# One-hot tables of the slot stage stored as pairs of edge columns instead of groups of fourteen

## The chip, the cores and the metric

One Trainium2 chip, one core of it. The metric is the device time of one execution in microseconds (us), as the median of several runs. The trace is of one profiled execution.

## The reference

The program computes one graph layer over 6250 nodes of 256 features, and then a mixture of experts:

```python
xn = _layernorm(x)
x = x + gnn(xn, W, edges) + linear_attention(xn)      # 100000 edges, 8 heads
# mixture of experts, top 2 of 8, hidden size 1024
logits = xt @ Wr + br
top_p, top_idx = top_k(softmax(logits), 2)
weights = top_p / top_p.sum(-1)
h = gelu(einsum('end,edh->enh', xe, W1) + b1)
y = einsum('enh,ehd->end', h, W2) + b2
out = (weights * y_of_the_two_picked_experts).sum(1)
x = x + out
```

Only the last part matters here. Each of the 6250 tokens picks two experts. The kernel sorts the picks into slots, 128 to a tile and 105 tiles in all (ST), so that every tile belongs to one expert.

## The kernel before

The work runs in stages one after the other: the edges are sorted and their degrees counted while the projections run (to about 360 us), the rows are gathered, summed and mixed with the attention (to about 1460 us), the router (L1529 to L1551) gives the logits, the picks are ranked into slots (to about 1545 us), the **slot tables** say which token stands in which slot, and from there to the end one tile after the other goes through its expert (L1586 to L1642).

The change lies in the slot tables. There are PICKS = 98 columns of picks (49 tiles of nodes, two picks each), every column with 128 picks, one for each partition. A pick's slot number is split into its place in the tile (0 to 127, `slot_at`) and its tile (0 to 104, `slot_tile`). For each column TensorE multiplies two one-hot matrices, the one of places (128 by 128) as the stationary operand and the one of tiles (128 by 210: 105 columns weighted with the column's number and 105 with the node's place in its tile) as the moving operand, and adds all 98 products in one PSUM tile. What comes out is the slot table: the pick in each slot.

The columns go in seven groups of PC = 14, and the buffers of a group alternate between two. The order of each engine is written out by hand, and semaphores tie them together:

- VectorE (`slot_digits`, L1056 to L1066, called seven times at L1068) waits for `pc_used` of the group before the last (L1059), compares the digits with the places (L1060) and with the tiles (L1061), drains and reports `pc_ready` (L1063), then multiplies the tile one-hots by the column's number (L1064), drains and reports `pc_ready` again. Ahead of the first group stands the table of digits `pc_digits` (L1050), a copy of 0 to 127, each repeated. `tensor_tensor` is written through the helper `tt`, so that its records have the line L562; `tensor_scalar` through `ts`, L565.
- ScalarE (L1335 to L1339) waits for the first `pc_ready` of a group and writes the other half of the moving operand, the tile one-hots scaled by the node's place; its helper has the line L1171. It reports `pc_rows`.
- TensorE (L1571 to L1576) waits for both, multiplies the fourteen columns of the group (L1575), and reports `pc_used`. One product with zeros opens the sum (L1570) and one closes it (L1577), which reports `tokens_ps`. Two transposes of the gates follow (L1580).
- VectorE then makes the token of each slot out of the sum (L1076 to L1086) and reports `slots_ready`; GpSimd, which has waited for it (L539), gathers the tokens' rows (L525) and TensorE transposes them (L1594) and begins the first product of an expert (L1606). The gates are copied out (L1094), which lets SyncE write them and the residual sums to memory (L430 to L435).
- SyncE loads the weights of the first four tiles as soon as the expert of every tile is known (L416, L428, L426).

Before the change the one-hots of a group are stored with the fourteen edge columns innermost: the operand of one product, `pc_at[g % 2][:, :, c]`, reads one element of two bytes out of every fourteen. VectorE's operations run over them in that order, rows of fourteen neighbouring elements at a time.

Of the kernel before, what the change touches and what calls it, by code (L numbers as in the profile page):

```python
# [14 lines left out]
F32, BF16, I32, I16 = mybir.dt.float32, mybir.dt.bfloat16, mybir.dt.int32, mybir.dt.int16  # L15
ALU = mybir.AluOpType
# [3 lines left out]
P = 128  # L20
# [43 lines left out]
ST = (N_NODES * TOPK - E) // P + E  # L64
# [4 lines left out]
PC = 14  # L69
# [40 lines left out]
def when(eng, tick, sem, value):  # L110

    if not isinstance(value, int):
        eng.wait_ge(sem, value)
        eng.sem_inc(tick, 1)
    elif value > 0:
        eng.wait_ge(sem, value)
# [13 lines left out]
def gps_layer(nc, x, src, dst, src_rest, dst_rest, gnn_w, wq, bq, wkv, bkv, wo, bo,  # L133
              wr, br, ln_gT, ln_bT, w1, b1, w2, b2, out):
    ctx = ExitStack()
    with ctx:
        def sb(name, words, dt=F32):
            return ctx.enter_context(nc.sbuf_tensor(name, [P, words], dt))

        def sem(name):  # L140
            return ctx.enter_context(nc.semaphore(name))
# [14 lines left out]
        W1A = sb("W1A", E * KD * H)  # L156
# [4 lines left out]
        BIG = sb("BIG", 5650)  # L161
        S1, S2 = KD * NT * P, NT * D

        def piece(area, at, n, dt=F32):

            words = n if dt in (F32, I32) else (n + 1) // 2
            ap = area[:, at:at + words]
            return ap if dt == F32 else ap.bitcast(dt)

        def grid(area, at, a, b, dt=F32):  # L170
            return piece(area, at, a * b, dt).rearrange("p (a b) -> p a b", b=b)

        ident, iota, tri, ones = (CONST[:, k * P:(k + 1) * P] for k in range(4))
        acc = grid(ACC, 0, NT + 1, D)

        def small(k, n=NT, dt=F32):
            return piece(SMALL, 50 * k, n, dt)

        rstd, nmr, mask, dinv, junk = (small(k) for k in range(5))
        gate0, gate1 = small(5), small(6)  # L180

        bqc, pcol = small(9, KD), piece(SMALL, 452, 1)
        g_s, b_s = grid(SMALL, 454, KD, E), grid(SMALL, 470, KD, E)
        col = [small(k, 50) for k in range(10, 24)]
# [69 lines left out]
        NE = NT * E  # L254
        R0 = KD * H * 4 + E * D
# [7 lines left out]
        exp_tot, exp_tiles, exp_base, slot_e, exp_i = (piece(BIG, 4592 + 16 * k, E) for k in range(5))  # L263
        expI = piece(BIG, 4680, E, I32)

        pc_digits = grid(BIG, 0, P, PC, BF16)
        pc_at = [grid(BIG, 896 * (1 + s), P, PC, BF16) for s in range(2)]
        pc_tile = [grid(BIG, 2688 + 736 * s, ST, PC, BF16) for s in range(2)]
        pc_tokens = [grid(W1A, R0 + 8 * NE + 1472 * s, 2 * ST, PC, BF16) for s in range(2)]
        slotI, digitI = piece(BIG, 4900, PICKS, I32), piece(BIG, 5000, PICKS, I32)  # L270
        slot_at, slot_tile, pick_col = (piece(BIG, 5100 + 50 * k, PICKS, BF16) for k in range(3))
        row_1, dump_pick = piece(BIG, 5250, 1), piece(BIG, 5252, 1)
# [22 lines left out]
        B = [ctx.enter_context(nc.psum_tensor(f"B{k}", [P, 512], F32)) for k in range(8)]  # L295
# [36 lines left out]
        res_ready, pc_rows = sem("res_ready"), sem("pc_rows")  # L332
# [225 lines left out]
        def _(dve):  # L558
            ch = Chain(dve, dve_steps)

            def tt(o, a, b, op):
                return dve.tensor_tensor(o, a, b, op)  # L562

            def ts(o, a, s1, op0, s2=None, op1=ALU.bypass):
                return dve.tensor_scalar(o, a, s1, s2, op0, op1)  # L565
# [167 lines left out]
            def sort_within(levels, at):  # L733
                for m in levels:
                    opposed_blocks(m, keys[at], keys[1 - at])
                    at = 1 - at
                    at = clean(m - 1, at)
                return at

            def clean(bits, at):  # L740
                for k in reversed(range(bits)):
                    half_cleaner(1 << k, keys[at], keys[1 - at])
                    at = 1 - at
                return at

            def compare_lanes(k, at, sign):

                assert at == SWAP_FROM[k]
                dve.sem_inc(swap_ready, 1)
                onehots(k, k % 2)  # L750
                for there in (swap_in, swap_in_2):
                    dve.wait_ge(there, 16 * sum(P // (2 * a) for a in SWAPS[0:k + 1]))
                dve.scalar_tensor_tensor(out=keys[1 - at], in0=swapped, scalar=-1.0, in1=keys[at], op0=ALU.mult, op1=ALU.min)
                dve.drain()
                if sign is not None:
                    ts(keys[1 - at], keys[1 - at], sign, ALU.mult)
                    dve.drain()
                return 1 - at

            ch.link(dve.tensor_copy(B[7][:, 0:P], iota))  # L760
            at = sort_within(range(1, 5), 0)
# [15 lines left out]
            at = sort_within(range(5, 11), at)  # L777
            at = compare_lanes(0, at, sg0)
            at = clean(10, at)
            at = compare_lanes(1, at, sg01)  # L780
            at = compare_lanes(2, at, None)
            at = clean(10, at)
# [264 lines left out]
            ch.sync()  # L1047
            dve.sem_inc(zero_ready, 1)
            ch.add(ts(digitI, slotI, P - 1, ALU.bitwise_and))
            ch.add(dve.tensor_copy(pc_digits, iota.unsqueeze(2).to_broadcast([P, P, PC])))  # L1050
            ch.sync()
            ch.link(dve.tensor_copy(slot_at, digitI))
            ch.link(ts(digitI, slotI, 7, ALU.logical_shift_right))
# [1 line left out]

            def slot_digits(g, s):  # L1056
                def cols(a, rows):
                    return a[:, bass.ds(g * PC, PC)].unsqueeze(1).to_broadcast([P, rows, PC])
                when(dve, tk_v, pc_used, g - 1)  # L1059
                tt(pc_at[s], pc_digits, cols(slot_at, P), ALU.is_equal)  # L1060
                tt(pc_tile[s], pc_digits[:, 0:ST, :], cols(slot_tile, ST), ALU.is_equal)  # L1061
                dve.drain()
                dve.sem_inc(pc_ready, 1)  # L1063
                tt(pc_tokens[s][:, 0:ST, :], pc_tile[s], cols(pick_col, ST), ALU.mult)  # L1064
                dve.drain()
                dve.sem_inc(pc_ready, 1)  # L1066

            for g in range(PICKS // PC):  # L1068
                slot_digits(g, g % 2)
# [97 lines left out]
        def _(act):  # L1167
            ch = Chain(act, act_steps)

            def cp(o, i, fn=ACT.Copy, **kw):  # L1170
                return nc.scalar.activation(o, i, fn, **kw)  # L1171
# [157 lines left out]
            for t in range(NT):  # L1329
                last = cp(acc[:, t, :], acc[:, t, :], scale=dinv[:, t:t + 1])  # L1330
# [4 lines left out]
            for g in range(PICKS // PC):  # L1335
                act.wait_ge(pc_ready, 2 * g + 1)
                if g >= 2:
                    act.wait_ge(pc_used, g - 1)
                cp(pc_tokens[g % 2][:, ST:2 * ST, :], pc_tile[g % 2], scale=row_1).then_inc(pc_rows, 1)  # L1339
            act.wait_ge(lnb_in, 48)  # L1340
            act.wait_ge(slot_e_in, 16)

# [19 lines left out]
        def _(pe):  # L1362
            mm = nc.tensor.matmul
# [207 lines left out]
            for g in range(PICKS // PC):  # L1571
                pe.wait_ge(pc_ready, 2 * g + 2)
                pe.wait_ge(pc_rows, g + 1)
                for c in range(PC):
                    last = mm(B[5][:, 0:2 * ST], pc_at[g % 2][:, :, c], pc_tokens[g % 2][:, :, c], start=False, stop=False)  # L1575
                last.then_inc(pc_used, 1)  # L1576
            mm(B[5][:, 0:2 * ST], zero_row[:, 0:P], zero_row[:, 0:2 * ST], start=False, stop=True).then_inc(tokens_ps, 1)  # L1577
            pe.wait_ge(gates_ready, 1)
            for c, gate in enumerate((gate0, gate1)):
                last = nc.tensor.transpose(B[6][0:NT, c * P:(c + 1) * P], gate, ident)  # L1580
# [52 lines left out]
            for e in range(E):  # L1633
                last = mm(B[5][:, 2 * e:2 * e + 2], reached[:, e, :], ones_2, start=True, stop=True)
# [36 lines left out]
```

## Time and profile before

| | |
|---|---|
| Median of 3 runs | 2377.87 us (2377.55 to 2380.19) |
| Profiled execution, span from first to last instruction | 2376.8 us |
| TensorE busy | 2121.1 us, 89% |
| VectorE, ScalarE, GpSimd busy | 1228.3, 1154.7, 1366.4 us |
| Mean granted TensorE clock | 0.967 of full speed |
| The 98 products of the slot tables | 1548.39 to 1585.79 us |

The profile gives the span of the profiled execution, from its first to its last instruction, and no other time of it; 1.07 us lie between this span and the median of the runs. Busy times add up the records of an engine.
### The profile page before, as it was taken

The page shows a single profiled execution, that of the slowest core. Times are in us where ns is not written, and L with a number is a line of the kernel's source. Part 1 is how long each engine was busy: PE and PEld are TensorE (multiplying, and loading weights), DVE is VectorE, ACT ScalarE, POOL GpSimd, SP SyncE. Part 2 cuts the span into 40 slices and gives each one's busy share as a digit, 9 for nine tenths or more (in the row PEclk, how much of TensorE's full clock was granted, in tenths as well). Part 3 has the DMA queues.
Part 4 walks back from the last instruction along what each step waited for, and adds up shares of the span by engine and source line. Part 5 has one row for each costly group of instructions (what it writes and reads, how often), then busy time and mean ns, then how long its engine had stood idle before and what let it go on. Part 6 is the DMA issues. An engine that isn't in the chain of part 4 may idle for free.

```text
span 2376.8 us, 50764 instructions
## 1 busy us (share of the span) xinstructions
PE 2121.1 (89%) x11974; PEld 1685.4 (71%) x11975; DVE 1228.3 (52%) x2165; ACT 1154.7 (49%) x2830; POOL 1366.4 (57%) x1380
## 2 busy tenths in 40 slices
PE   2999887889988888888989996689999999999997
PEld 1666555766666666666666674348999999999997
DVE  8998996555655655565655667442222222222221
ACT  3564335666666666666666665822322233222332
POOL 3424774777777777777777773014444544444443
PEclk9999888999999999999999999859999999999999
DMA  4000005333333333333333342647666666666663
GB/s 153 1 9 20 5 4 160 104 106 104 105 105 105 106 104 106 104 106 104 106 104 103 104 123 83 223 152 210 181 186 181 177 180 181 187 180 177 179 181 76
DMA packets 135355, 290.30 MB, mean 122 GB/s; under 512 B 28452, under 2 KB 76768, under 8 KB 135171
## 3 DMA queue, kind: packets, MB, share of 16 engines
q0 software_dynamic: 68736, 140.65, 23.6%
q1 hardware_dynamic: 66563, 149.00, 19.2%
q8 instruction: 23, 0.38, 0.1%
q14 instruction: 33, 0.27, 0.0%
HBM read 253.61 MB, written 34.37 MB: 121 GB/s over the span
## 4 chain that ended last, share of the span: by engine, by line
PE 54%; DVEq 12%; DVE 11%; issue 11%; POOL 9%; DMA 2%; ACT 0%; POOLq 0%; SPq 0%; ACTq 0%
PE B L1502 16%; PE B L1606 16%; PE B L1615 15%; POOL edge_rows L503 5%; DVE ACC L562 5%; POOL BIG L516 4%; DVEq L899 4%; DVEq L891 2%; DVEq L731 2%; PE B L1475 2%; PE B L1575 2%; DVE W2A L562 1%; DVE BIG L562 1%; DVEq L898 1%; PE B L1594 1%
## 5 line engine op out<-in xcount | busy, mean ns | idle before, releaser
L516 POOL DMA_INDIRECT BIG<-table,W2A x848 | 801.7, 945 | 279.1 <-issue 226.6
L562 DVE TENSOR_TENSOR ACC<-ACC,B 128x512 f32 x848 | 582.9, 687 | 397.2 <-PE B L1502 290.9
L1171 ACT ACTIVATE BIG<-B,SMALL 128x128 f32<-128x128 f32 (+1 forms) x889 | 250.4, 387 | 531.4 <-PE B L1606 531.4
L1502 PE MATMUL B<-BIG,W2A 128*128 128x256 f32 x1696 | 418.2, 390 | 74.9 <-DVE ACC L562 60.0
L1502 PE MATMUL B<-BIG 128*128 128x256 f32 x1696 | 415.7, 389 | 36.9 <-DVE ACC L562 19.2
L1502 PEld LDWEIGHTS B<-BIG,W2A 128*128 128x128 f32 x1696 | 290.6, 189 | 178.8 <-issue 153.1
L1502 PEld LDWEIGHTS B<-BIG 128*128 128x128 f32 x1696 | 298.6, 190 | 145.8 <-issue 105.1
L1606 PEld LDWEIGHTS B<-BIG,W1A 128*128 128x128 f32 x3360 | 393.4, 193 | 10.1 <-DVE BIG L565 2.6
L1606 PE MATMUL B<-BIG,W1A 128*128 128x128 f32 x3360 | 394.3, 276 | 3.8 <-DVE BIG L565 3.8
L1615 PE MATMUL B<-W2A,BIG 128*128 x1680 | 381.9, 381 | 1.8 <-issue 1.1
L536 POOL DMA_INDIRECT out_dram<-BIG,SMALL x105 | 170.5, 1623 | 342.4 <-DVE BIG L565 324.7
L1615 PEld LDWEIGHTS B<-W2A,BIG 128*128 128x128 f32 x1680 | 312.2, 191 | 40.9 <-issue 2.5
L1171 ACT ACTIVATE W2A<-W2A 128x256 f32<-128x256 f32 x424 | 180.7, 496 | 199.1 <-PE B L1502 199.1
L1171 ACT ACTIVATE BIG<-W2A 128x256 f32<-128x256 f32 x424 | 180.8, 497 | 172.0 <-PE B L1502 172.0
L565 DVE TENSOR_SCALAR BIG<-B,SMALL 128x128 f32<-128x128 f32 x210 | 76.5, 406 | 289.4 <-PE B L1594 287.4
L562 DVE TENSOR_TENSOR BIG<-B,W1A 128x256 f32<-128x256 f32 x105 | 44.6, 425 | 270.0 <-PE B L1615 269.7
L503 POOL DMA_INDIRECT edge_rows<-BIG x128 | 124.5, 973 | 60.8 <-issue 41.4
L562 DVE TENSOR_TENSOR W1A<-W2A,B 128x2048 bf16<-128x2048 f32 (+1 forms) x98 | 151.8, 1621 | 13.8 <-PE B L1426 13.5
L1171 ACT ACTIVATE BIG<-B 128x256 f32<-128x256 f32 (+1 forms) x172 | 65.2, 408 | 168.4 <-PE B L1386 135.5
L525 POOL DMA_INDIRECT BIG<-token_x,SMALL x53 | 50.5, 952 | 148.7 <-DVEq L1086 132.8
L1171 ACT ACTIVATE BIG<-BIG,CONST 128x1024 f32<-128x1024 f32 x106 | 121.8, 1150 | 7.8
L1171 ACT ACTIVATE W2A<-W2A,CONST 128x1024 f32<-128x1024 f32 x106 | 121.7, 1149 | 7.8
(250 smaller groups left out, 1949.5 us busy)
## 6 DMA issues: line engine op xcount, KB each, us to landing
W1A<-in_w SPq DMA_DIRECT2D x105, 1024.0 KB
BIG<-table,W2A POOLq DMA_INDIRECT x848
W2A<-in_w SPq DMA_DIRECT2D x1, 8192.0 KB, 27.7
token_x<-BIG SPq DMA_DIRECT2D x24, 256.0 KB, 2.1
out_dram<-ACC SPq DMA_DIRECT2D x1, 6144.0 KB
W2A<-in_x SPq DMA_DIRECT2D x1, 3584.0 KB, 13.4
table<-ACC SPq DMA_DIRECT2D x2, 1792.0 KB, 9.9
W2A<-in_x SPq DMA_DIRECT2D x1, 2560.0 KB
```

The source lines that it names most:

```text
L503: pool.indirect_dma_start(edge_rows, bass.IndirectOffsetOnAxis(ap=row_all[:, r:r + 1], axis=0), keysI[0][:, ROW * r:ROW * (r + 1)], None). ...
L516: pool.indirect_dma_start(G[h][:, u, :], None, table, bass.IndirectOffsetOnAxis(ap=dst_T[:, c:c + 1], axis=0)).then_inc(gath[h][u // 2], 16)
L525: pool.indirect_dma_start(x_in[t % 4], None, token_x, bass.IndirectOffsetOnAxis(ap=slot_token[:, t:t + 1], axis=0)).then_inc(xs_in[t % 4], 16)
L536: pool.indirect_dma_start(out, bass.IndirectOffsetOnAxis(ap=slot_row[:, t:t + 1], axis=0), y_out[t % 2], None, compute_op=ALU.add).then_in ...
L562: return dve.tensor_tensor(o, a, b, op)
L565: return dve.tensor_scalar(o, a, s1, s2, op0, op1)
L731: dve.drain()
L899: dve.drain()
L1171: return nc.scalar.activation(o, i, fn, **kw)
L1502: last = mm(B[u][:, k * D:(k + 1) * D], OH[h % 2][:, u, k * P:(k + 1) * P], G[h][:, u, :], start=True, stop=True)
L1606: last = mm(B[2 * s + c // 4][:, c % 4 * P:(c % 4 + 1) * P], w1_buf[s4][:, k, c * P:(c + 1) * P], x_inT[s][:, k, :], start=k == 0, stop=k ...
L1615: last = mm(B[7][:, 0:D], hidT[s][:, k, :], W2A[:, bass.ds(e * (KH * D) + k * D, D)], start=k == 0, stop=k == KH - 1)
```

## The change

The fourteen edge columns of a group are stored as seven pairs. A pair holds the one-hots of two columns interleaved, so that one column's elements are two elements apart. The table of digits holds each digit twice instead of fourteen times, and VectorE's operations read it anew for each of the seven pairs. Sizes of the group's buffers, the number of instructions, the waits and the data stay as they were; the table of digits shrinks from 1792 to 256 elements.

```diff
+        def edge_pairs(area, at, edges, digits):
+            return piece(area, at, edges * digits, BF16).rearrange("p (b d two) -> p b d two", d=digits, two=2)
...
-        pc_digits = grid(BIG, 0, P, PC, BF16)
-        pc_at = [grid(BIG, 896 * (1 + s), P, PC, BF16) for s in range(2)]
-        pc_tile = [grid(BIG, 2688 + 736 * s, ST, PC, BF16) for s in range(2)]
-        pc_tokens = [grid(W1A, R0 + 8 * NE + 1472 * s, 2 * ST, PC, BF16) for s in range(2)]
+        pc_digits = piece(BIG, 0, 2 * P, BF16).rearrange("p (d two) -> p d two", two=2)
+        pc_at = [edge_pairs(BIG, 896 * (1 + s), PC, P) for s in range(2)]
+        pc_tile = [edge_pairs(BIG, 2688 + 736 * s, PC, ST) for s in range(2)]
+        pc_tokens = [edge_pairs(W1A, R0 + 8 * NE + 1472 * s, PC, 2 * ST) for s in range(2)]
...
-            ch.add(dve.tensor_copy(pc_digits, iota.unsqueeze(2).to_broadcast([P, P, PC])))
+            ch.add(dve.tensor_copy(pc_digits, iota.unsqueeze(2).to_broadcast([P, P, 2])))
...
             def slot_digits(g, s):
                 def cols(a, rows):
-                    return a[:, bass.ds(g * PC, PC)].unsqueeze(1).to_broadcast([P, rows, PC])
+                    return a[:, bass.ds(g * PC, PC)].rearrange("p (b two) -> p b two", two=2).unsqueeze(2).to_broadcast([P, PC // 2, rows, 2])
+
+                def digits(rows):
+                    return pc_digits[:, 0:rows, :].unsqueeze(1).to_broadcast([P, PC // 2, rows, 2])
                 when(dve, tk_v, pc_used, g - 1)
-                tt(pc_at[s], pc_digits, cols(slot_at, P), ALU.is_equal)
-                tt(pc_tile[s], pc_digits[:, 0:ST, :], cols(slot_tile, ST), ALU.is_equal)
+                tt(pc_at[s], digits(P), cols(slot_at, P), ALU.is_equal)
+                tt(pc_tile[s], digits(ST), cols(slot_tile, ST), ALU.is_equal)
                 dve.drain()
                 dve.sem_inc(pc_ready, 1)
-                tt(pc_tokens[s][:, 0:ST, :], pc_tile[s], cols(pick_col, ST), ALU.mult)
+                tt(pc_tokens[s][:, :, 0:ST, :], pc_tile[s], cols(pick_col, ST), ALU.mult)
...
-                cp(pc_tokens[g % 2][:, ST:2 * ST, :], pc_tile[g % 2], scale=row_1).then_inc(pc_rows, 1)
+                cp(pc_tokens[g % 2][:, :, ST:2 * ST, :], pc_tile[g % 2], scale=row_1).then_inc(pc_rows, 1)
...
-                    last = mm(B[5][:, 0:2 * ST], pc_at[g % 2][:, :, c], pc_tokens[g % 2][:, :, c], start=False, stop=False)
+                    last = mm(B[5][:, 0:2 * ST], pc_at[g % 2][:, c // 2, :, c % 2], pc_tokens[g % 2][:, c // 2, :, c % 2], start=False, stop=False)
```

## Rows read from the trace of the kernel before

**Rows 1.** The chain that ended last, 1542 to 1594 us: start us, us, what.
```profile
1542.96 1.01 DVE BIG L1050
...
1544.74 1.09 DVE BIG L562
1545.83 0.87 DVEq L1062
1546.71 0.02 issue
1546.73 1.53 ACT W1A L1171
1548.26 0.14 issue
1548.39 37.40 PE B L1575 x98
1585.79 0.29 PE B L1577
...
1593.37 0.80 PE B L1606 x2
```

**Rows 2.** The 98 products (L1575), and the product with zeros (L1570): durations in ns.
```profile
L1575 PEld LDWEIGHTS B<-W1A,BIG x98: 138/141/164, 1548.4 to 1584.9; 128*128 128x128 bf16 x98
L1575 PE MATMUL B<-W1A,BIG x98: 551/559/566, 1548.4 to 1585.2; 128*128 128x210 bf16 x98
...
L1570 PE MATMUL B<-BIG x1: 352/352/352, 1542.7 to 1542.7; 1*128 1x210 bf16 x1
```

**Rows 3.** VectorE in order of time, by form: start, us, engine, line, operation.
```profile
1547.83 1.93 DVE L562 TENSOR_TENSOR BIG<-BIG 128x1792 bf16<-128x1792 bf16 x2
...
1553.92 1.93 DVE L562 TENSOR_TENSOR BIG<-BIG 128x1792 bf16<-128x1792 bf16 x2 [3.12 <-PE B L1575]
```

**Rows 4.** Groups of VectorE instructions by form, 1540 to 1592 us: busy us, mean ns.
```profile
L562 DVE TENSOR_TENSOR BIG<-BIG 128x1792 bf16<-128x1792 bf16 x7 | 7.6, 1093 | 12.7 <-PE B L1575 12.5
L562 DVE TENSOR_TENSOR W1A<-BIG 128x1470 bf16<-128x1470 bf16 x7 | 6.5, 924 | 0.8
L562 DVE TENSOR_TENSOR BIG<-BIG 128x1470 bf16<-128x1470 bf16 x7 | 6.4, 917 | 0.0
L1050 DVE CAST BIG<-CONST 128x1792 bf16<-128x1792 f32 x1 | 1.1, 1085 | 0.0
...
L1085 DVE CAST SMALL<-BIG 128x105 int32<-128x105 f32 x1 | 0.2, 216 | 0.0
```

**Rows 5.** Engine busy time and granted clock (PEclk) in five stretches.
```profile
1519.00:1521.00 2.00, 0.00 (x0) 0.00 (x0) 1.82 (x4) 2.00 (x6) 0.00 (x0) 1.00 1.07 375
...
1523.00:1525.00 2.00, 0.00 (x0) 0.00 (x0) 1.90 (x4) 2.00 (x7) 0.00 (x0) 0.50 1.10 347
...
300.00:360.00 60.00, 50.05 (x454) 34.55 (x454) 56.59 (x38) 19.66 (x66) 43.38 (x46) 0.86 0.04 4
...
1548.39:1585.79 37.40, 37.40 (x99) 13.84 (x99) 17.41 (x21) 9.13 (x6) 0.00 (x0) 0.50 0.30 113
1593.00:1600.00 7.00, 6.00 (x34) 5.76 (x34) 0.76 (x3) 0.71 (x1) 4.29 (x5) 0.68 1.06 364
```

**Rows 6.** TensorE in order of time in two stretches at full clock.
```profile
341.81 0.58 PE L1426 MATMUL B<-W1A 128*128 128x49 bf16 x16
342.23 1.11 PE L1392 MATMUL B<-BIG 128*128 128x256 f32 x4
...
1614.78 3.81 PE L1606 MATMUL B<-BIG,W1A 128*128 128x128 f32 x32 [1.81 <-DVE BIG L565]
1618.43 0.38 PE L1594 MATMUL B<-CONST,SMALL 128*128 128x128 f32 x2
```

**Rows 7.** Records of L1426 (341.5 to 342.4 us) and L1384 (150 to 180 us).
```profile
L1426 PE MATMUL B<-W1A x16: 183/185/187, 341.8 to 342.2; 128*128 128x49 bf16 x16
L1426 PEld LDWEIGHTS B<-W1A x15: 95/96/98, 341.8 to 342.2; 128*128 128x128 bf16 x15
...
L1384 PE MATMUL B<-W1A x6: 384/384/385, 152.3 to 179.4; 3*128 3x512 bf16 x6
```

**Rows 8.** VectorE by form, 180 to 360 us: one-hots with an operand in PSUM.
```profile
L562 DVE TENSOR_TENSOR W1A<-W2A,B 128x2048 bf16<-128x2048 f32 x44 | 100.3, 2280 | 10.3 <-PE B L1426 10.3
L562 DVE TENSOR_TENSOR W1A<-W2A,B 128x784 bf16<-128x784 f32 x44 | 42.3, 961 | 0.0
```

**Rows 9.** The loads of the first four expert weights: SyncE's issue, and the DMA.
```profile
1551.42 4.30 SPq L426 DMA_DIRECT2D W1A<-in_w  x4
...
1560.00:1565.00 5.00, 5.00 (x14) 1.84 (x13) 2.53 (x4) 1.52 (x1) 0.00 (x0) 0.50 0.68 271
1565.00:1570.00 5.00, 5.00 (x14) 1.84 (x13) 2.53 (x4) 1.52 (x1) 0.00 (x0) 0.50 0.00 0
```

## The prediction

> **What bounds the kernel now.** I read the chain that ended last first. The slot tables are one link of it, nearly unbroken: VectorE makes the first group's one-hots, ScalarE the other half of the moving operand, and then TensorE alone holds the chain for 37.40 us with its 98 products; the closing product, the token arithmetic and the gather follow, and the first expert product starts at 1593.37 [rows 1]. All that comes after waits for this stage, so what is saved in it moves the end by as much, unless another wait takes its place.
>
> Then the products themselves. They start 381 ns apart (98 from 1548.39 to 1585.72, where the closing product starts), and one record takes 559 ns, so about 178 ns of a record lie beside the next one. The product with zeros has the same 210 columns, sums into the same PSUM tile at the same clock, but does not read with a step of 14: 352 ns, thus 352 - 178 = 174 ns of its own time [rows 2]. The 207 ns between are what goes with the step. The weight loads take 141 ns, and TensorE is never without a product from the first to the last. The granted clock is 0.50 over the stage, the 1.2 GHz level [rows 5].
>
> VectorE is not the bound: a group takes it 3.09 us when nothing holds it (1544.74 to 1547.83), but from the third group on it waits for TensorE, 3.12 us and then about 2.35 us each time [rows 1, 3].
>
> **The change, part by part.**
>
> *The digits' copy* shrinks from 1792 to 256 elements. It lies on the chain. From 1085 ns for 1792 and 216 ns for 105 a line gives 0.515 ns an element, so 0.29 us in place of 1.08: 0.79 us less [rows 4]. The first group's VectorE work then starts at 1543.95, and TensorE's first product 3.65 us later, as before (1548.39 - 1544.74), at 1547.60 [rows 1].
>
> *VectorE's three operations* have the same number of elements, all of two bytes, and each still moves along neighbours, though only two at a time before the digit changes. Before they cost 1093, 917 and 924 ns; the first two differ by 176 ns for 322 elements, 0.55 ns each. Operations on one-hots with a PSUM operand cost (2280 - 961) / (2048 - 784) = 1.04 ns each [rows 4, 8]. So the operations run at the double rate now. Bounds: unchanged, or the single rate, 1792 x 1.04 + 0.14 = 2.01 us and 1.68 us twice. I take unchanged: a run of two still holds the pair that such a rate must take together, and the destination is the same unbroken stretch. ScalarE's operation has the same elements and runs of 210; I take its 1.53 us [rows 1], which then lies partly beside VectorE's 0.92 us.
>
> *The products.* Between the unit step (174 ns) and a step of fourteen (381 ns), the nearest row is a step of the same four bytes: the f32 products of an expert read neighbours of four bytes, and 32 of them with 128 columns follow each other in 1618.43 - 1614.78 = 3.65 us, 0.89 ns a column, at full clock [rows 6]. That bounds 210 columns by 187 ns, and they may be held by more than reading there. At the 1.2 GHz level the unit-step value is 0.83 ns a column; I take 175 ns. At the 2.4 GHz level two-byte neighbours cost (384 - 185) / (512 - 49) = 0.43 ns a column, 90 ns for 210 [rows 7]. The weight load gets a step of two as well: between 96 ns (unit step) and 141 ns [rows 2, 7], beside a product either way, since loads of 96 ns stand beside products that start 26 ns apart (16 in 0.42 us) [rows 6, 7].
>
> *Who is late next.* At 175 ns a group takes TensorE 2.45 us, less than VectorE's 3.09. A buffer comes free 0.20 us after the group's end (1548.39 + 14 x 0.381 = 1553.72, VectorE starts at 1553.92 [rows 1, 3]). So from VectorE's start of a group to its start two groups later: 3.65 + 2.45 + 0.20 = 6.30 us, against 2 x 3.09 = 6.18 for VectorE alone. The seventh group starts 3 x 6.30 = 18.90 us after the first, TensorE begins it at 1543.95 + 18.90 + 3.65 = 1566.50 and ends at 1568.95. Before: 1585.72. **Gain 16.8 us** with the clock at half. With full clock a group takes 1.26 us, VectorE alone sets the pace, 6 x 3.09 = 18.54, and the end is at 1566.14 + 1.26 = 1567.40. **Gain 18.3 us**.
>
> Which clock? The clock stayed at 0.50 for the whole of 37.40 us of unbroken records, while in the stretch from 300 to 360, with TensorE busy 50 of 60 us, it was 0.86 [rows 5]. After the change TensorE takes twice as many columns in a microsecond but pauses in each group. I expect some of the stage at each level and take the middle, **17.5 us**. The Trainium skill says in TensorE: Matmul & The Clock Gate, What's actually happening, that activity releases the throttle; by the busy record alone that did not happen here in 37.40 us. If it did throughout the new stage, the sum would be the 18.3 us above.
>
> *What could be late behind it.* The weights of the first four tiles are issued at 1551.42 on an event that does not depend on the products, and the DMA is silent from 1565 on [rows 9]; the first expert product would start at about 1576, so some 11 us remain. The residual write and the gathers wait for the stage itself and shift with it. The gate arithmetic on VectorE after the last group, under 1.1 us, ends by 1543.95 + 18.90 + 3.09 + 1.1 = 1567.0, beside the last products. The clock at the start of the expert stage may fall otherwise: it was 0.68 between 1593 and 1600 [rows 5]. From 1519 to 1525 TensorE had no products, and the clock was 1.00 over the first two of these microseconds and 0.50 over the last two [rows 5]. Between the closing product and the first expert product lie 7.6 us with hardly any, so the expert stage starts low as before; I allow 1 us both ways.
>
> **The sum**: span 2376.8 - 17.5 = 2359.3 us; what lies around it, 1.07 us to the median of the runs, stays: 2360.4 us. About 0.2% (4.8 us) is what a measurement of this kernel can tell from no change.
>
> **The rivals.**
>
> 1. *Weight loads no longer covered.* At 381 ns the load had room; it may turn out to stand in line. The Trainium skill says under The mechanism in the same page that loads overlap running products only where the row groups differ, which by its word excludes it for full-height products. Worked out from rows, load and product in line cost between 100 + 175 = 275 ns (the zeros' load and the unit-step loads, 96 to 100 ns) and 141 + 175 = 316 ns [rows 2, 7]. 98 of them from 1547.60 on end at 1574.6 to 1578.6: gain 11.1 to 7.1 us, 2366.8 to 2370.8 us. Against it: the 26 ns distances beside 96 ns loads [rows 6, 7]. Chance 0.06.
>
> 2. *VectorE drops to the single rate*, because the runs are only two long. 2.01 + 1.68 + 1.68 + 0.16 (the present pauses, 3.09 - 2.93) = 5.53 us a group, and TensorE starts 5.33 us after VectorE: 1543.95 + 33.18 + 5.33 + 2.45 = 1584.9, gain 0.8 us, 2377.1 us. VectorE has become the bound and the gain is gone. Chance 0.05.
>
> 3. *Slower: VectorE pays for each run.* If the single rate holds and every run of two costs one element's time more, 1.5 x 1.04 = 1.56 ns an element: 2.94 + 2.43 + 2.43 + 0.16 = 7.96 us a group, TensorE starts 7.0 us after it, and the end is at 1543.95 + 47.8 + 7.0 + 2.45 = 1601.2: 15.5 us slower, 2393.4 us. It decides from a group time of about 5.65 us. For it speaks only that no row here has bf16 runs of two. Against it: the present runs of fourteen cost nothing visible. Chance 0.03.
>
> 4. *The step does nothing*, the 207 ns come from something else in these operands, as from 128 full rows. Then only the 0.79 us remain: 2377.1 us. Against it: 16 products with 128 full rows at 26 ns [rows 6]. Chance 0.02.
>
> **How the numbers follow.** My forecast has 0.84, at 2360.4 us; its own range is 2358 to 2363.5 (the two clocks, 187 ns in place of 175, about 1 us for the expert stage, a microsecond of scatter). Rival 1's nearer end belongs in the range; rivals 2 to 4, together 0.10, stay outside. Range 2357.5 to 2368. Faster by over 0.2%: 0.84 + 0.06 = 0.90; within: 0.05 + 0.02 = 0.07; slower: 0.03.
>
> **What would show it.** L1575's products start about 175 or 90 ns apart inside a group, with a record of about 350 ns or 260 ns, and TensorE is idle between groups; VectorE's waits for L1575 shrink from 2.35 us to near nothing; its operations still take 1.09, 0.92 and 0.92 us (near 2.0 and 1.7: rival 2, above: rival 3); its seven groups follow at 3.1 us; L1050 takes 0.3 us; the closing product starts at 1567 to 1569 us; the first expert product at about 1576. Distances of 275 ns and more inside a group would be rival 1, 381 ns rival 4. A weight DMA as the releaser of the first expert product would prove my margin wrong.

## The result and the profile after

The changed kernel takes 2361.76 us (median of 4 runs, 2359.28 to 2366.42) against 2379.03 us of the kernel before on the same chips (4 runs, 2377.55 to 2382.61). The ratio is 0.9926, 95% interval 0.9914 to 0.9938: 17.3 us faster, where 17.5 us were forecast.

The chain that ended last, in the changed kernel, over the same stretch as [rows 1] (start us, us, what):

```profile
1549.07 1.09 DVE BIG L566
1550.16 0.87 DVEq L1069
1551.06 1.53 ACT W1A L1178
1552.59 0.14 issue
1552.72 2.62 PE B L1582 x14
1555.37 1.09 DVE BIG L566
...
1567.73 1.09 DVE BIG L566
1568.83 0.87 DVEq L1069
1569.72 1.53 ACT W1A L1178
1571.25 0.14 issue
1571.39 2.55 PE B L1582 x14
1573.94 0.20 PE B L1584
```

Where one block of 98 products held the chain for 37.40 us, TensorE now has only the first and the last fourteen products in it. Between them the chain runs on VectorE. TensorE in order of time shows the seven groups, each with the idle time ahead of it in brackets:

```profile
1552.72 2.61 PE L1582 MATMUL B<-W1A,BIG 128*128 128x210 bf16 x14 [4.52 <-ACT W1A L1178]
1555.82 1.88 PE L1582 MATMUL B<-W1A,BIG 128*128 128x210 bf16 x14 [0.48 <-ACT W1A L1178]
1559.03 1.49 PE L1582 MATMUL B<-W1A,BIG 128*128 128x210 bf16 x14 [1.33 <-ACT W1A L1178]
1562.12 1.49 PE L1582 MATMUL B<-W1A,BIG 128*128 128x210 bf16 x14 [1.60 <-ACT W1A L1178]
1565.21 1.50 PE L1582 MATMUL B<-W1A,BIG 128*128 128x210 bf16 x14 [1.60 <-ACT W1A L1178]
1568.30 2.61 PE L1582 MATMUL B<-W1A,BIG 128*128 128x210 bf16 x14 [1.59 <-ACT W1A L1178]
1571.39 2.55 PE L1582 MATMUL B<-W1A,BIG 128*128 128x210 bf16 x14 [0.48 <-ACT W1A L1178]
1573.88 0.26 PE L1584 MATMUL B<-BIG 1*128 1x210 bf16 x1
...
1581.48 6.65 PE L1613 MATMUL B<-BIG,W1A 128*128 128x128 f32 x32 [1.01 <-DVE BIG L569]
```

A group of 2.61 us holds products (2.61 - 0.35) / 13 = 174 ns apart, one of 1.49 us (1.49 - 0.26) / 13 = 95 ns apart: the two levels of the clock. Both occur in one stage. The granted clock in three stretches of it (PEclk is the third number from the right) was 0.50, then up to 1.00, then in between:

```profile
1550.00:1555.00 5.00, 2.27 (x14) 1.90 (x14) 4.64 (x6) 2.37 (x2) 0.00 (x0) 0.50 0.01 0
...
1560.00:1565.00 5.00, 2.00 (x20) 1.53 (x17) 4.52 (x6) 2.98 (x2) 0.00 (x0) 1.00 1.03 415
1565.00:1570.00 5.00, 3.20 (x24) 2.73 (x25) 4.64 (x6) 1.86 (x3) 0.00 (x0) 0.69 0.40 163
```

VectorE, in order of time and by form, and its groups of instructions (the answers to [rows 3] and [rows 4]):

```profile
1548.01 0.28 DVE L1054 CAST BIG<-CONST 128x256 bf16<-128x256 f32 x1
...
1552.16 1.93 DVE L566 TENSOR_TENSOR BIG<-BIG 128x1792 bf16<-128x1792 bf16 x2
...
1555.37 1.93 DVE L566 TENSOR_TENSOR BIG<-BIG 128x1792 bf16<-128x1792 bf16 x2 [0.24 <-PE B L1582]
...
L566 DVE TENSOR_TENSOR BIG<-BIG 128x1792 bf16<-128x1792 bf16 x7 | 7.6, 1092 | 0.9 <-PE B L1582 0.2
L566 DVE TENSOR_TENSOR W1A<-BIG 128x1470 bf16<-128x1470 bf16 x7 | 6.5, 926 | 0.8
L566 DVE TENSOR_TENSOR BIG<-BIG 128x1470 bf16<-128x1470 bf16 x7 | 6.4, 917 | 0.0
```

The operations kept their length, the wait for TensorE fell from 12.5 us in all to 0.24 us, once.

**Where the time went.** From the start of the digits' copy to the closing product it was 1542.88 to 1585.72, 42.84 us; now it is 1548.01 to 1573.88, 25.87 us: 16.97 us less. From there to the first expert product it was 7.65 us before and is 7.60 now; from that product to the end of the span it is 783.4 and 783.2 us. But all this starts 5.13 us later in the profiled execution of the changed kernel, so the spans (2376.8 and 2364.7) differ by only 12.1 us. Those 5 us arose ahead of the stage, in code that the change leaves alone. Part of it is seen at the scattering of the edge rows, whose longest issue took 3499 ns here (2733 ns before), and GpSimd's first gather begins at 397.25 in place of 393.58. The profiled execution was the slowest of the four (2366.42 us). In a second profile of the same kernel the longest issue is 2370 ns, the span 2361.7 us and the stage the same length within 0.2 us; the digits' copy starts at 1544.81. Two kernels of the experiments add products behind the closing one and are the changed kernel up to it: there the copy starts at 1545.27 and 1542.29 us, the latter earlier than in the kernel before, with a longest issue of 1075 ns. So the 5 us belong to the execution, not to the change. What makes one execution later than another was not found.

### The profile page after: what moved, and what is told of

Its sections match the earlier page's. It is cut to its first block, busy times and chain, and to the rows that moved or that the text cites. A ratio compares the mean times of both kernels' runs of the same rounds, so it can differ in the third digit from the quotient of the medians.

```text
span 2364.7 us, 50764 instructions
## 1 busy us (share of the span) xinstructions
PE 2095.4 (89%) x11974; PEld 1678.7 (71%) x11975; DVE 1226.2 (52%) x2165; ACT 1154.7 (49%) x2830; POOL 1372.2 (58%) x1380
## 4 chain that ended last, share of the span: by engine, by line
PE 54%; DVEq 13%; DVE 12%; issue 11%; POOL 7%; DMA 2%; ACT 0%; POOLq 0%; SPq 0%; ACTq 0%
PE B L1509 17%; PE B L1613 16%; PE B L1622 15%; POOL edge_rows L507 5%; DVE ACC L566 5%; DVEq L903 4%; DVEq L895 2%; DVEq L735 2%; PE B L1482 2%; POOL BIG L520 1%; DVE BIG L566 1%; DVE W2A L566 1%; DVEq L902 1%; PE B L1601 1%; PE B L1551 1%
```

## The experiments

The length of the stage is given below from VectorE's first comparison to the start of the closing product. It is 40.98 us before (1544.74 to 1585.72) and 24.81 us in the changed kernel (1549.07 to 1573.88); this measure leaves out what happens ahead of the stage. The two kernels with extra products (the probes below) run the changed kernel's code up to the closing product, so that there are four profiles of its stage:

| Profile of the changed stage | Stage, us | Last fourteen products, us | From the copy's start to the closing product, us (before: 42.84) |
|---|---|---|---|
| first | 24.81 | 2.55 | 25.87, so 16.97 less |
| second | 24.98 | 2.61 | 26.04, so 16.80 less |
| in the probe of the moving operand | 23.99 | 1.61 | 25.05, so 17.79 less |
| in the probe of the stationary operand | 23.94 | 1.56 | 25.00, so 17.84 less |

A row of the last one:

```profile
1565.79 1.56 PE L1582 MATMUL B<-W1A,BIG 128*128 128x210 bf16 x14 [0.60 <-ACT W1A L1178]
```

The stage thus differs by about 1 us from execution to execution, with the clock that its last group meets.

### Which operand's step costs the time

Only the moving operand in fourteens:

```diff
-        pc_tokens = [edge_pairs(W1A, R0 + 8 * NE + 1472 * s, PC, 2 * ST) for s in range(2)]
+        pc_tokens = [grid(W1A, R0 + 8 * NE + 1472 * s, 2 * ST, PC, BF16) for s in range(2)]
...
-                    last = mm(..., pc_at[g % 2][:, c // 2, :, c % 2], pc_tokens[g % 2][:, c // 2, :, c % 2], ...)
+                    last = mm(..., pc_at[g % 2][:, c // 2, :, c % 2], pc_tokens[g % 2][:, :, c], ...)
```

(with `pc_tile` and VectorE's reads for it in fourteens too, and a second table of digits.)

> Only the moving operand keeps the step of fourteen elements; the stationary one is in pairs. Theory (the stream of the moving operand sets the distance): products start 380 ns apart, records near 559 ns, weight loads near 100 ns, groups 5.3 us apart, the stage as before the change (37 us of products). Rival (the stationary operand's step costs it): 175 ns at half clock or 95 ns at full clock, groups 3.1 us apart. Rival (both share it): something between, 250 to 300 ns.

Only the stationary operand in fourteens, with VectorE's reads for it in fourteens too, and the second table of digits:

```diff
-        pc_at = [edge_pairs(BIG, 896 * (1 + s), PC, P) for s in range(2)]
+        pc_at = [grid(BIG, 896 * (1 + s), P, PC, BF16) for s in range(2)]
...
-                    last = mm(..., pc_at[g % 2][:, c // 2, :, c % 2], pc_tokens[g % 2][:, c // 2, :, c % 2], ...)
+                    last = mm(..., pc_at[g % 2][:, :, c], pc_tokens[g % 2][:, c // 2, :, c % 2], ...)
```

> Only the stationary operand keeps the step of fourteen; the moving one is in pairs. Theory: weight loads of 141 ns as before the change, but products 175 ns (half clock) or 95 to 140 ns (full clock) apart, groups 3.1 us apart, the stage as after the change. Rival (loads in line with the products): 141 + 175 = 316 ns apart, groups 4.4 us. Rival (the stationary step was the cost): 380 ns and 5.3 us.

These are the records of the products and loads, first with the moving operand in fourteens, then with the stationary one:

```profile
L1587 PEld LDWEIGHTS B<-W1A,BIG x98: 104/127/128, 1555.4 to 1591.6; 128*128 128x128 bf16 x98
L1587 PE MATMUL B<-W1A,BIG x98: 536/557/559, 1555.5 to 1592.0; 128*128 128x210 bf16 x98
```

```profile
L1587 PEld LDWEIGHTS B<-W1A,BIG x98: 138/151/164, 1547.9 to 1569.1; 128*128 128x128 bf16 x98
L1587 PE MATMUL B<-W1A,BIG x98: 254/289/379, 1548.0 to 1569.3; 128*128 128x210 bf16 x98
```

The moving operand alone brings back 377 ns from product to product (1555.46 to 1592.44 for 98) and a stage of 40.63 us. The stationary operand alone leaves the stage at 25.16 us, though its loads take 151 ns. There is one run of each kernel: 2384.96 and 2362.16 us, beside one of 2381.02 us of the kernel before. The first one's digits' copies start at 1549.75 us, 7 us later than in the profile of the kernel before, so its total says little about the stage. The loads are covered in both; my expectation of "near 100 ns" for the loads of the first kernel missed (127 ns), without effect.

### What one step costs

The changed kernel with extra products behind the closing one, before TensorE takes up the experts. Nobody reads their sums:

```diff
+            flat_w, flat_m = (piece(W1A, R0 + 8 * NE + 1472 * s, 2 * ST * PC, BF16) for s in range(2))
+            def probe(n, step, wstep=1):
+                for _ in range(n):
+                    mm(B[4][:, 0:2 * ST], flat_w[:, 0:P * wstep:wstep], flat_m[:, 0:2 * ST * step:step], start=True, stop=True)
+            for step in (14, 8, 7, 4, 2, 1):
+                probe(28, step)
+            probe(56, 1)
+            for step in (2, 4, 7, 8, 14):
+                probe(28, step)
```

> The changed kernel with 364 extra products of 128 x 210 behind the slot tables, whose sums nobody reads: 28 each with the moving operand's step at 14, 8, 7, 4, 2, 1 elements, then 56 with step 1, then 28 each with 2, 4, 7, 8, 14; stationary operand always with step 1. Theory (what counts is how many reads fall in the same 16 bytes): steps 1 and 2 at 175 ns (half clock) and about 90 ns (full clock), step 4 (two reads per 16 bytes) the same or little above, steps 7, 8 and 14 about 380 ns and alike. Rival (cost grows with the step in bytes): 7 and 8 in the middle between 2 and 14. If the cost is a fixed time for each read it is 380 ns at full clock too; if it is clock cycles it is 190 ns there.

Records of the second half's blocks, with steps 2, 4 and 7 in this order:

```profile
L1597 PE MATMUL B<-W1A x29: 253/256/258, 1616.1 to 1618.7; 128*128 128x210 bf16 x29
...
L1597 PE MATMUL B<-W1A x28: 347/367/369, 1618.9 to 1624.0; 128*128 128x210 bf16 x28
...
L1597 PE MATMUL B<-W1A x28: 502/506/507, 1624.2 to 1632.9; 128*128 128x210 bf16 x28
```

Granted clock over parts of the probes (steps 8, 7, 4, 4, then 1, then 4, 7, 7; PEclk is the third number from the right):

```profile
1582.00:1591.00 9.00, 9.00 (x26) 3.07 (x25) 0.00 (x0) 0.00 (x0) 0.00 (x0) 0.50 1.06 365
1592.00:1600.00 8.00, 8.00 (x26) 3.14 (x25) 0.00 (x0) 0.00 (x0) 0.00 (x0) 0.50 0.42 131
1601.00:1603.00 2.00, 2.00 (x12) 1.31 (x11) 0.00 (x0) 0.00 (x0) 0.00 (x0) 0.50 0.00 0
1604.00:1606.00 2.00, 2.00 (x12) 1.21 (x11) 0.00 (x0) 0.00 (x0) 0.00 (x0) 1.00 0.00 0
...
1609.00:1616.00 7.00, 7.00 (x81) 7.00 (x79) 0.00 (x0) 0.00 (x0) 0.00 (x0) 1.00 0.01 2
...
1619.00:1624.00 5.00, 5.00 (x29) 3.06 (x27) 0.00 (x0) 0.00 (x0) 0.00 (x0) 1.00 0.00 0
1624.00:1627.00 3.00, 3.00 (x11) 1.13 (x10) 0.00 (x0) 0.00 (x0) 0.00 (x0) 1.00 0.00 0
1628.00:1633.00 5.00, 5.00 (x17) 1.95 (x16) 0.00 (x0) 0.00 (x0) 0.00 (x0) 0.50 0.00 0
```

Each block has 28 products (56 the middle one). In the trace the blocks of the second half begin at 1611.20 (step 1), 1616.24 (2), 1618.90 (4), 1624.15 (7), 1633.25 (8) and 1643.63 us (14), the first one (14) at 1570.76, the second at 1581.29. The length of a block over its number of products is the distance:

| Step of the moving operand (elements, bytes) | ns a product | 16-byte stretches that 210 reads touch |
|---|---|---|
| 1, 2 | 90 | 27 |
| 2, 4 | 95 | 53 |
| 4, 8 | 187 | 105 |
| 7, 14 | 325 | 183 |
| 8, 16 | 371 | 210 |
| 14, 28 | 376 | 210 |

The stretches are counted from a start that is a multiple of 16 bytes. The block of step 7 from 1624.15 runs through the fall of the clock, and its records keep 502 to 507 ns; step 4 has 187 ns in the block that the rise falls into (1600.77 to 1606.00) as in the one at full clock. So the cost is a time, not a number of TensorE's cycles, and it goes with the stretches of 16 bytes that the reads begin: 187 / 105, 325 / 183 and 371 / 210 all give 1.77 to 1.78 ns. Step 14 costs a little more, 376 ns here and 381 in the kernel before (1.79 and 1.81 ns), which stays unexplained. This agrees with my theory's main point and refutes "7, 8 and 14 alike": at 14 bytes one read in eight still falls in the stretch of the one before, and that is how much less the step of 7 costs. The clock sets the other bound, 90 ns a product at full speed and 175 at half, and the larger of the two holds: 27 stretches at 1.78 ns would be 48 ns, and step 1 has 90; 53 would be 94 ns, and step 2 has 95 at full clock, 174 at half. The Trainium skill says in Advanced Engine Details and Errata, SBUF Cachelines, that at least two hits on a line of 16 bytes are needed to absorb the access latency. Read as "two are enough" that does not hold at full clock: step 4 has two, and costs 187 ns where step 1 costs 90. Four, as in this change, are.

The same for the stationary operand, with other steps:

```diff
+            for wstep in (14, 8, 4, 2, 1):
+                probe(28, 1, wstep)
+            probe(28, 2, 2)
+            probe(28, 1, 14)
+            probe(28, 2, 14)
+            probe(28, 14, 14)
```

> The changed kernel with 252 extra products of 128 x 210 behind the slot tables, whose sums nobody reads: stationary step 14, 8, 4, 2, 1 with moving step 1, then stationary and moving step 2 and 2, 14 and 1, 14 and 2, 14 and 14 (stationary first). Theory: the load's record grows from 96 to 141 ns with the step, the distance of the products stays 175 ns (half clock) and 90 ns (full clock) except for the last 28, at 380 ns. Rival (a strided load stops being covered once products take 90 ns): above 120 ns with stationary step 14 at full clock.

Records with stationary and moving step 14 and 1, then 14 and 2:

```profile
L1597 PE MATMUL B<-W1A x29: 252/253/258, 1582.9 to 1585.4; 128*128 128x210 bf16 x29
L1597 PEld LDWEIGHTS B<-W1A x27: 137/138/139, 1583.0 to 1585.3; 128*128 128x128 bf16 x27
...
L1597 PE MATMUL B<-W1A x28: 257/261/267, 1585.5 to 1588.2; 128*128 128x210 bf16 x28
L1597 PEld LDWEIGHTS B<-W1A x27: 138/141/143, 1585.6 to 1588.2; 128*128 128x128 bf16 x27
```

28 products with a stationary step of 14 take 2.52 us from 1582.97, 90 ns each, as with step 1, beside loads of 138 ns. Only together with a moving step of 2 is it 100 ns. The products' stream covers the loads throughout. The clock was 1.00 in all these blocks, and it fell in the last one, where both steps are 14:

```profile
1567.70:1588.00 20.30, 20.30 (x224) 20.30 (x223) 2.88 (x13) 0.00 (x0) 6.61 (x7) 1.00 0.82 274
1589.00:1593.00 4.00, 4.00 (x12) 1.54 (x11) 0.00 (x0) 0.00 (x0) 0.00 (x0) 1.00 0.77 245
1594.00:1598.00 4.00, 4.00 (x12) 1.51 (x11) 0.00 (x0) 0.00 (x0) 0.00 (x0) 0.50 0.05 18
```

The products of this block are 380 ns apart before the fall and after it. So at step 14, too, the cost is the same time at either clock.

### Why pairs and not single columns

```diff
-            return piece(area, at, edges * digits, BF16).rearrange("p (b d two) -> p b d two", d=digits, two=2)
+            return piece(area, at, edges * digits, BF16).rearrange("p (b d) -> p b d", d=digits)
...
-                    return a[:, bass.ds(g * PC, PC)].rearrange("p (b two) -> p b two", two=2).unsqueeze(2).to_broadcast([P, PC // 2, rows, 2])
+                    return a[:, bass.ds(g * PC, PC)].unsqueeze(2).to_broadcast([P, PC, rows])
```

> Each edge column stored alone (groups of one), so that TensorE reads neighbours and VectorE's innermost step over the edges' digits is 0. Theory (VectorE's double rate needs the pair): its operations take about 2.0, 1.7 and 1.7 us, a group 5.5 us, the stage ends near where it ended before the change: 0 to 1 us faster than before the change. Rival (the layout does not matter to VectorE): 1.09, 0.92, 0.92 us, groups 3.1 us apart, 17 us faster than before, like the changed kernel.

VectorE and TensorE in order of time, one group each:

```profile
1556.40 3.62 DVE L566 TENSOR_TENSOR BIG<-BIG 128x1792 bf16<-128x1792 bf16 x2
1560.14 1.69 DVE L566 TENSOR_TENSOR W1A<-BIG 128x1470 bf16<-128x1470 bf16 x1
```

```profile
1561.92 2.63 PE L1582 MATMUL B<-W1A,BIG 128*128 128x210 bf16 x14 [2.93 <-DVEq L1072]
```

(The table of digits and the operands of the product follow the same layout.) It is the theory's case: 3.62 us in place of 1.93 for the two comparisons, 1.69 in place of 0.93, groups 5.56 us apart (5.53 had been worked out for rival 2), TensorE idle for more than half of each. The stage takes 41.43 us; the ratio to the kernel before is 0.9994, interval 0.9985 to 1.0004. TensorE reads neighbours here and nothing is gained, because VectorE has become the bound. Of the three layouts tried, fourteens, pairs and single columns, only the pair keeps both engines fast.

### What bounds the changed stage

VectorE compares the tiles first, so that ScalarE can start while the places are compared:

```diff
-                tt(pc_at[s], digits(P), cols(slot_at, P), ALU.is_equal)
                 tt(pc_tile[s], digits(ST), cols(slot_tile, ST), ALU.is_equal)
                 dve.drain()
                 dve.sem_inc(pc_ready, 1)
+                tt(pc_at[s], digits(P), cols(slot_at, P), ALU.is_equal)
```

> The changed kernel, but VectorE compares the tiles first and reports them, then the places and the tokens. Theory (VectorE sets the pace, ScalarE's operation stands in the way only at the first and last group): group time 3.09 us or slightly less, TensorE starts a group 3.1 us after VectorE in place of 3.65, the stage 0.5 us shorter, total ratio to the changed kernel within noise. Rival (ScalarE's operation is in the loop): group time falls too, 1 to 3 us in all.

The stage is 24.17 us (1547.54 to 1571.71). Its last group ran at the half clock, as in the first two profiles of the changed kernel, and beside those it is 0.64 to 0.81 us shorter; the two in which the last group ran faster (23.99 and 23.94 us) are no fair measure for it. TensorE starts a group 3.06 us after VectorE in place of 3.65, and the groups stay 3.09 us apart, as expected. In total 2364.01 us, ratio to the kernel before 0.993, interval 0.9913 to 0.9946; the changed kernel beside it 2365.34 us and 0.9937. The two can't be told apart by their times.

GpSimd in VectorE's place for the third operation:

```diff
-                tt(pc_tokens[s][:, :, 0:ST, :], pc_tile[s], cols(pick_col, ST), ALU.mult)
...
+                pool.tensor_tensor(pc_tokens[g % 2][:, :, 0:ST, :], pc_tile[g % 2], col_no, ALU.mult).then_inc(pc_gates, 1)
```

> The changed kernel, but GpSimd, idle in this stage, multiplies the tile one-hots with the column's number in VectorE's place. Theory (VectorE is the bound of the changed stage): VectorE's group falls from 3.09 to about 2.1 us; if GpSimd takes 2 us or less the groups follow 2.1 to 2.5 us apart and the stage is 4 to 6 us shorter. If GpSimd's operation takes over 3.1 us it becomes the bound itself and the stage is longer: 7 x (its time - 3.1 us). Rival (TensorE's buffers or ScalarE are the bound): groups stay 3.1 us apart though VectorE idles.

(TensorE then waits for GpSimd's report, and GpSimd and ScalarE for VectorE's one report a group.) VectorE by form, and two operations of GpSimd, the first and the third:

```profile
L573 DVE TENSOR_TENSOR BIG<-BIG 128x1792 bf16<-128x1792 bf16 x7 | 14.9, 2132 | 5.9 <-PE B L1586 5.7
L573 DVE TENSOR_TENSOR BIG<-BIG 128x1470 bf16<-128x1470 bf16 x7 | 8.8, 1262 | 0.0
```

```profile
1545.70 3.50 POOL L549 TENSOR_TENSOR W1A<-BIG 128x1470 bf16<-128x1470 bf16 x1 [91.62 <-DVEq L1076]
...
1554.62 2.63 POOL L549 TENSOR_TENSOR W1A<-BIG 128x1470 bf16<-128x1470 bf16 x1 [1.89 <-DVEq L1076]
```

None of my cases came true. GpSimd takes 2.63 us, less than 3.1, but the groups are 4.53 us apart and the stage takes 34.41 us: 9.6 us more. VectorE's comparisons take 2132 and 1262 ns in the mean, where they took 1092 and 917. The lengthening lies where the two engines overlap: the comparison that starts at 1555.46, while GpSimd works until 1557.25, takes 2745 ns, and the one behind it, with GpSimd idle, 911 ns. GpSimd's first operation, which starts while VectorE compares, took 3.50 us; the later ones, which had begun before VectorE's comparison did, took 2.63. So the two slow each other down where they overlap. GpSimd's operation also comes after the comparisons, in a loop with TensorE's release of the buffer: 3.58 us of comparisons, 2.64 of GpSimd and 2.63 of products, with 0.2 us between them, are the 9.05 us from a group's start to that of the second after it. The kernel has 2372.04 us, ratio to before 0.9966, interval 0.9955 to 0.9978. It does not settle by itself that VectorE is the bound; that rests on the chain above and on the waits.

The changed kernel once more, without an edit, on the chip of the last three kernels:

> The changed kernel once more, beside the others: 16.5 to 18.5 us faster than before; in its profile the groups of the stage 3.1 us apart and the closing product 24.1 to 25.2 us after VectorE's first comparison.

2365.34 us, ratio 0.9937, interval 0.992 to 0.9953, which is 15.4 us by the medians. That misses the 16.5 to 18.5 us expected; the interval, 11 to 19 us, still holds them. The stage itself takes 24.98 us (1545.87 to 1570.85), as expected; its last three groups ran at the half clock. It has two waits of 0.24 us for TensorE, the first profile one.

## Why the prediction was right

**The stage is the chain, and what it saves arrives.** This held: 16.97 us less in the stage, 0.2 us of difference from there to the end, medians 17.3 us apart. The closing product starts at 1573.88 and the first expert product at 1581.48; less the 5.13 us by which that execution was late these are 1568.75 and 1576.35, where 1567 to 1569 and about 1576 were forecast. That the medians meet the 17.5 us to 0.2 us is chance: the interval of the ratio runs from 14.8 to 20.5 us, and the repetition gave 15.4.

**The digits' copy.** It took 0.28 us, where 0.29 had been taken.

**VectorE's operations unchanged.** This held: 1092, 917, 926 ns. Rival 2's price was right (5.56 us a group against 5.53) but a run of two does not trigger it. It came with single columns, where the innermost step of one input is 0.

**The products.** They were 174 and 95 ns apart for the 175 and 90 taken. For the step of four bytes the prediction chose the values of neighbours, where its f32 rows allowed up to 187 ns; no row showed that choice. The probe shows why it came out: the reads touch 53 stretches, which at 1.78 ns each stay near the clock's own 90 ns and far below its 175. Rival 4 is out: the moving step alone brings the 377 ns back. The step of 2 in the probe has the same 95 ns.

**The loads stay covered.** This held. Rival 1 is out: products stand 90 ns apart beside loads of 138 ns. The Trainium skill lists in TensorE: Matmul & The Clock Gate, The mechanism, that loads overlap running products only where the row groups differ; these rows of full-height products contradict it, as do the 26 ns of [rows 6]. The same section also names the background weight buffer as a target for which a load goes ahead of running products, and the rows agree with that.

**Who is late next.** It is VectorE, at 3.09 us a group; the loop through TensorE took 6.30 us for two groups once (1549.07 to 1555.37), exactly the sum of 3.65 + 2.45 + 0.20.

**The clock.** The prediction had 16.8 us for the half clock throughout and 18.3 us for the full clock, and took the middle. Both levels occurred in every profile of the stage, but they did not average. What counts is the level that the last group meets, since its length lies on the chain whole: at the half clock the stage saved 16.97 and 16.80 us, with most of it at full clock 17.79 and 17.84 us. What the full clock saves in the middle groups is mostly idle time of TensorE; only the loop of 0.12 us a pair of groups is given back there. So 17.5 us lie between the two cases and were not met by any profile; they are near the mean of the four, 17.35 us. Why the clock falls ahead of the last group in one execution and not in the next was not tried.

**Behind the stage.** The first expert product starts 7.60 us after the closing one; what releases it is VectorE, not a weight load. Its 32 products took 6.65 us in place of 5.78, inside the microsecond allowed, and hidden: the end did not move by it.

The Trainium skill's rule that activity releases the throttle (TensorE: Matmul & The Clock Gate, What's actually happening) did not come out of unbroken records in [rows 5], with 37.40 us of them at 0.50. The probes show what differed: with steps 7 and 8 the records are as unbroken and the clock stays at 0.50, in the block of step 4 it rises, with steps 1 and 2 it stays at 1.00, and in the later block of step 7 and in the block with both steps 14 it falls. Quick reads alone were not enough either: with single columns and with GpSimd's multiplication, where TensorE pauses 2.9 and 1.9 us between groups, all groups took 2.63 us, the length at the half clock.

## What to carry to other kernels

Read the distance of products against the number of their columns: 381 ns for 210 columns, where the same product from pairs had 174, was the whole finding, while the busy share said 100%. Lay the moving operand so that four or more of its reads fall in 16 bytes; the stationary one matters little as long as the stream covers its load. And choose the layout for the engine that writes it as well: pairs kept VectorE's double rate, single columns lost it and with it the whole gain. When the clock changes within a stage, ask which piece of it lies on the chain: a faster clock in front of an idle gap gains nothing.

## What was not expected

- A moving operand's read costs 1.77 ns for each stretch of 16 bytes that it begins, at either clock; two reads to a stretch (187 ns for 210 columns) are not enough at full clock. At the half clock they cost 187 ns beside 175.
- VectorE's two-operand comparisons and a `tensor_tensor` of GpSimd slow each other where they overlap: a comparison of 1092 ns took 2745 ns, GpSimd's 2.63 us became 3.50 once. So an idle GpSimd was no help.
- Slow strided reads kept TensorE's clock at half. The change therefore gained twice, by the reads in every execution and by the clock, of which about 1 us reached the end, only in the two of four profiles whose last group ran mostly at full clock.
